# Two-layer attention and MoE block: the probability-times-values step of a head pair moved ahead of the next head's scores

### Which function is being tuned?

```python
x = x + 0.5 * _L0_ffn_ref(_layernorm(x), ffn_weight, rram_variation)
x = x + _L0_attn_ref(_layernorm(x), ...)          # the change is in here
x = x + 0.5 * _L0_ffn_ref(_layernorm(x), ffn_weight, rram_variation)
x = x + 0.5 * _L1_ffn_ref(_layernorm(x), ...)     # routed experts
x = x + _L1_attn_ref(_layernorm(x), ...)
x = x + 0.5 * _L1_ffn_ref(_layernorm(x), ...)
...
# inside _L0_attn_ref
scores = jnp.einsum('bhqd,bhkd->bhqk', q_full, k_full) * SCALE
scores = jnp.where(causal, scores, jnp.finfo(scores.dtype).min)
attn = jax.nn.softmax(scores.astype(jnp.float32), axis=-1).astype(v.dtype)
out = jnp.einsum('bhqk,bhkd->bhqd', attn, v)
return out.transpose(0, 2, 1, 3).reshape(b, s, NH * D_V) @ Wo.T
```

### What does the change do?

In the loops of TensorE, ScalarE and VectorE in `first`, `outputs` of the pair (n - 4) / 2 moves from the end of the even iterations to a place ahead of the work on head n: ahead of `scores(n)` on TensorE, of `exps(n)` on ScalarE and of `maxima(n)` on VectorE. No operation, buffer or semaphore is added or taken away.

```diff
@@ TensorE
             for n in range(END):
+                if n % 2 == 0 and 0 <= n - LAG < N:
+                    outputs((n - LAG) // 2)
                 if n < N:
                     scores(n)
                 if n + 2 < N:
                     project(n + 2)
-                if n % 2 == 0 and 0 <= n - LAG < N:
-                    outputs((n - LAG) // 2)
                 if n % 2 == 1 and 0 <= n - LAG - 1 < N:
                     add_output((n - LAG - 1) // 2)
```

### What does the profiler show before the change?

How to read it: one execution, slowest core, us unless ns; L and a number is a source line. 1 busy time by engine, 2 the same in 40 slices (tenths; PEclk the granted TensorE clock), 3 DMA queues, 4 the chain that set the end, 5 groups by cost and what they waited for, 6 DMA issues and landing times. The chain is left out here.

```text
span 1512.5 us, 28040 instructions
## 1 busy us (share of the span) xinstructions
PE 1130.2 (75%) x10132; PEld 789.4 (52%) x10132; DVE 1100.9 (73%) x2529; ACT 684.2 (45%) x1729; POOL 664.8 (44%) x899
## 2 busy tenths in 40 slices
PE   3898888888776426624898998999999999625640
PEld 2555555554443326522565665666666666525640
DVE  6598989998886546615898786878887778536625
ACT  2454555555443235513655544454555454225520
POOL 2254545546877107751433223345555432105770
PEclk8899999999997657866999999999999999958765
DMA  8198655765566079943775498667744434259958
GB/s 244 40 207 168 165 122 136 147 129 134 137 135 137 2 176 205 230 56 111 157 161 115 74 173 195 145 154 185 149 104 98 79 71 71 53 136 201 241 76 278
DMA packets 474030, 211.65 MB, mean 140 GB/s; under 512 B 352965, under 2 KB 471283, under 8 KB 473888
## 3 DMA queue, kind: packets, MB, share of 16 engines
q1 hardware_dynamic: 456848, 188.49, 56.9%
q0 software_dynamic: 14976, 20.81, 7.3%
q10 hardware_dynamic: 2064, 0.52, 0.2%
HBM read 74.04 MB, written 54.33 MB: 85 GB/s over the span
## 5 line engine op out<-in xcount | busy, mean ns | idle before, releaser
L915 ACT ACTIVATE p<-s_ps,nmax 128x512 f32<-128x512 f32 (+3 forms) x256 | 131.8, 526 | 171.8 <-DVE nmax L1072 171.8
L1842 ACT ACTIVATE p_<-s_ps_,nmax_ 128x512 f32<-128x512 f32 (+3 forms) x256 | 131.7, 526 | 117.3 <-DVE nmax_ L1927 115.8
L1392 POOL TENSOR_SCALAR p_hl<-p,rinv 128x512 f16<-128x512 f32 (+3 forms) x256 | 173.1, 676 | 22.1
L2124 POOL TENSOR_SCALAR p_hl_<-p_,rinv_ 128x512 f16<-128x512 f32 (+3 forms) x256 | 160.4, 626 | 22.1
L2122 POOL TENSOR_SCALAR rinv_s_<-rinv_ 128x4 f32<-128x4 f32 x64 | 14.9, 233 | 331.8 <-DVE rinv_ L1932 301.4
L1086 DVE SCALAR_TENSOR_TENSOR p_hl<-p,rinv_s,p_hl 128x512 f16<-128x512 f32 (+3 forms) x256 | 147.8, 627 | 17.1 <-POOL p_hl L1392 17.1
L811 PE MATMUL s_ps<-kT,qT 128*128 128x512 f16 (+3 forms) x768 | 141.0, 313 | 24.3 <-ACT p L915 22.6
L1941 DVE SCALAR_TENSOR_TENSOR p_hl_<-p_,rinv_s_,p_hl_ 128x512 f16<-128x512 f32 (+3 forms) x256 | 139.6, 567 | 7.0 <-POOL p_hl_ L2124 7.0
L1710 PE MATMUL s_ps_<-kTh,qT_ 128*128 128x512 f16 (+3 forms) x768 | 129.2, 299 | 7.0 <-DVE kTh L1921 7.0
L1724 PE MATMUL o_ps_<-pT,v 128*128 128x512 f16 (+3 forms) x768 | 116.3, 302 | 15.8 <-issue 11.1
L1072 DVE TENSOR_REDUCE nmax<-s_ps 128x1 f32<-128x512 f32 (+3 forms) x256 | 107.3, 477 | 8.1 <-PE s_ps L811 7.6
(11 more groups left out here) (277 smaller groups left out, 2532.1 us busy)
## 6 DMA issues: line engine op xcount, KB each, us to landing
sums<-blank_sums SPq DMA_DIRECT2D x32, 512.0 KB, 3.5
rows<-blank_rows SPq DMA_DIRECT2D x8, 1386.0 KB, 9.6
gu<-gupT SPq DMA_DIRECT2D x48, 192.0 KB
gu_<-gupT SPq DMA_DIRECT2D x48, 192.0 KB, 6.2
sums_sb<-sums SPq DMA_DIRECT2D x16, 512.0 KB, 5.9
y<-sums SPq DMA_DIRECT2D x16, 512.0 KB, 8.7
xs<-rows SPq DMA_DIRECT2D x12, 462.0 KB, 5.2
xs_<-rows SPq DMA_DIRECT2D x12, 462.0 KB, 5.3
```

Source lines behind the costliest of these rows:

```text
L915: act.activation(p_tile(n, i), s_ps[:, Q_AT[i]:Q_AT[i] + (i + 1) * P], ACT.Exp, bias=nmax[par][:, i:i + 1], accum_out=total[par][:, i:i + ...
L1392: pool.tensor_scalar(split_part(n, i, 0), p_tile(n, i), rinv[par][:, i:i + 1], P_SCALE, ALU.mult, ALU.mult).then_inc(hi_pool, 1)
L1842: act.activation(p[par][:, Q_AT[i]:Q_AT[i] + cols], s_ps[:, Q_AT[i]:Q_AT[i] + cols], ACT.Exp, bias=nmax[par][:, i:i + 1], accum_out=total[ ...
L2124: pool.tensor_scalar(split_part(n, i, 0), p[par][:, Q_AT[i]:Q_AT[i] + (i + 1) * P], rinv[par][:, i:i + 1], P_SCALE, ALU.mult, ALU.mult).th ...
```

### How long did it take before?

| | before |
|---|---|
| median of 3 runs | 1517.01 us (1514.23 to 1524.14) |
| profiled execution, its own time | 1514.23 us |
| its span | 1512.5 us |
| mean granted TensorE clock | 0.886 |
| PE / DVE / ACT / POOL busy | 1130.2 / 1100.9 / 684.2 / 664.8 us |

### Faster or slower?

Change in run time: +3.1%.

The changed kernel takes 1562.53 us (median of 4 runs, 1560.98 to 1572.04), the kernel before in the same comparison 1515.62 us. The ratio is 1.0312, with a 95% interval from 1.0254 to 1.0371. That is 47 us, where 20 were forecast.

The account below looks back on a forecast made before the run. The prediction took VectorE to bound the kernel where the change acts; new waits of 1.1 to 1.6 us less 0.7 us given back left 0.4 to 0.9 us for each of 32 pairs, about 20 us: 1537 us, between 1510 and 1568.

Parts of the forecast that it names:

- VectorE bounds the stage: Between 250 and 300 us VectorE was read as busy 49.57 of 50 us, TensorE 43.95, so VectorE sets the time.
- each new wait counts: With no work removed or added, time moves only through waits, and each new wait of VectorE counts in full.
- the data lands one more transpose's time, 1.7 us, after the queue's end: Transposes of the pair shown: queue ends at 269.32, landing estimated 6.76 / 4 = 1.7 us later, at 271.0.
- the handovers: Passing the product's result between TensorE, ScalarE and VectorE was put at some 0.3 us a pair.
- the new wait of each pair: VectorE's added waiting for the moved outputs, ahead of the maxima: 1.1 to 1.6 us for each pair.
- the sum: After landing at 271.0: 1.82 us TensorE, 0.62 ScalarE, 0.68 VectorE; maxima start at 274.1, not 272.59.
- one pair was taken for all 32: The net 0.4 to 0.9 us, from the pair at 262.56 to 274.1, was applied to each of 32 pairs.
- The give-back: Old VectorE waits that the new order would remove, before `oT` and for GpSimd, counted as 0.7 us a pair.
- the moved operation gave GpSimd time: VectorE would shed some of its 17.1 us of waits for GpSimd, as GpSimd gains time.
- old waits before `oT`: VectorE's 11.6 us of waits before 24 low parts of the output, taken as 0.5 us a pair.
- The way to a faster kernel: Transposes land before TensorE comes; half the old waits saved, scaled to 32 pairs, gives about 1496 us; faster by over 1%: 0.12.
- 28.7 us of old waits: VectorE's waits before `oT` and for GpSimd, 11.6 + 17.1 us in 22 pairs, most of which could be shed.

### Why the direction was right and the size too small

**The main cause, shown.** The product of a pair of heads now stands ahead of the next head's scores and maxima, and there its data, the four DMA transposes of the probabilities, has not landed yet. TensorE stands for it (88.4 us before the product's matmuls, 13.1 before the change), and VectorE, which bounds the stage, waits for `oT` 88.4 us in place of 18.0. With the same order but a product that reads data already landed, the kernel took 1509.3 us, 0.9964 of the kernel before; the old order with the same edit took 1508.1. So the late landing, with the lower clock that follows TensorE's stands, is the whole of the 47 us, and no cost of the order itself can be seen.

**That VectorE bounds the stage, and that each new wait counts, was right.** Its busy time is the same (1100.9 and 1099.4 us in all), the stage ends 51.4 us later, and its idle before `oT` grew by 70.4 us. VectorE's engine queue is a strict FIFO by the Trainium skill, "TensorE: Matmul & The Clock Gate", Architectural detail: the array is 16× 32×32, not 1× 128×128. The trace agrees: with ScalarE's and VectorE's part moved alone, the scores of a head started at 269.73 us, and its maxima, though the first scores had long been there, only at 277.88, right behind the `oT` that waited until 277.27. That kernel took 1587.0 us. With TensorE's part moved alone the wait turns up as 68.2 us before the maxima instead, and the kernel took 1549.1 us: either engine's new place is enough.

**That the data lands one more transpose's time, 1.7 us, after the queue's end was about right.** In the 27 pairs of the changed kernel in which TensorE stood, the product started 1.46 to 2.69 us after it, 1.55 in the median. Between TensorE, ScalarE and VectorE the handovers, put at some 0.3 us without a row, took 0.04 and 0.03 us in the pair at 266.88.

**The step that failed is the new wait of each pair, put at 1.1 to 1.6 us** from one pair's landing, product, copy and low part. It measured 88.4 / 32 = 2.8 us. Two things were missing from it.

First, the sum gave the product 1.82 us, its length in the old order. After a stand TensorE runs it slower. These are products of the changed kernel in its timeline, TensorE only:

```profile
240.84 1.82 PE L825 MATMUL o_ps<-pT_arena,c_nat 128*64 128x512 f16 x24
253.78 1.82 PE L825 MATMUL o_ps<-pT_arena,c_nat 128*64 128x512 f16 x24 [0.79 <-DMA pT_arena<-p_hl]
266.88 3.41 PE L825 MATMUL o_ps<-pT_arena,c_nat 128*64 128x512 f16 x24 [2.92 <-DMA pT_arena<-p_hl]
...
386.99 3.41 PE L825 MATMUL o_ps<-pT_arena,c_nat 128*64 128x512 f16 x24 [4.11 <-DMA pT_arena<-p_hl]
403.09 3.23 PE L825 MATMUL o_ps<-pT_arena,c_nat 128*64 128x512 f16 x24 [4.01 <-DMA pT_arena<-p_hl]
```

After no stand or a short one the product takes 1.82 us, after most of the longer ones 2.75 to 3.41. (At 465.79 it took 1.82 behind a stand of 3.68 us; at 341.81 it took 3.15, with 1 us of work between it and a stand of 5.21.) The busy time by engine of the changed kernel during the products at 253.78 and 266.88 (length, then PE, PEld, DVE, ACT, POOL, then the granted clock):

```profile
253.80:255.60 1.80, 1.80 (x25) 1.25 (x26) 1.80 (x7) 0.30 (x1) 1.69 (x3) 1.00 0.78 258
266.90:270.20 3.30, 3.30 (x24) 1.91 (x24) 2.52 (x11) 1.78 (x4) 1.33 (x4) 0.50 0.41 137
```

The second, behind 2.92 us of standing, ran at the lower of TensorE's two levels, 1.2 in place of 2.4 GHz. The mean granted clock from 250 to 300 us fell from 1.00 to 0.90. Over the stage the product's busy time rose from 62.3 to 87.8 us, 25.5 us or 0.8 us a pair. By the Trainium skill, "TensorE: Matmul & The Clock Gate", Part 1: The HAM clock gate (the "warmup" mystery), the gate falls back to half rate when the engine has been idle; the trace agrees, with 3.41 against 1.82 us. How much of the 47 us this slowdown carries, no median shows. With twelve filler matmuls ahead of the wait for the landing the product's busy time fell to 64.1 us, but the kernel took 1558.6 us: in 11 of the 32 pairs the fillers ended with the landing or after it, and VectorE's waits before `oT` rose there by 15.9 us. In the other 21 pairs they fell by 15.3 us. So some 15 us, a third of the loss, is an estimate of the lower clock's share, and the rest would be the landing itself.

Second, one pair was taken for all 32. It lies where VectorE is busiest; that fits a VectorE that comes late, with its side work, so that the data is early. The same wait elsewhere in the changed kernel, from the timeline of VectorE:

```profile
168.05 0.69 DVE L1091 SCALAR_TENSOR_TENSOR oT<-o_ps,oT 128x512 f16<-128x512 f32 x1 [5.94 <-ACT oT L922]
...
256.45 0.69 DVE L1091 SCALAR_TENSOR_TENSOR oT<-o_ps,oT 128x512 f16<-128x512 f32 x1 [0.52 <-ACT oT L922]
270.96 0.69 DVE L1091 SCALAR_TENSOR_TENSOR oT<-o_ps,oT 128x512 f16<-128x512 f32 x1 [1.50 <-ACT oT L922]
...
406.99 0.69 DVE L1091 SCALAR_TENSOR_TENSOR oT<-o_ps,oT 128x512 f16<-128x512 f32 x1 [4.05 <-ACT oT L922]
...
439.06 0.69 DVE L1091 SCALAR_TENSOR_TENSOR oT<-o_ps,oT 128x512 f16<-128x512 f32 x1 [6.29 <-ACT oT L922]
```

The seven pairs from 270 to 370 us wait 10.9 us, 1.6 each, the top of the forecast, and that agreement is in part luck: four of their products ran long, by 5.5 us in all, a term that the sum did not have. The seven from 370 to 470 us wait 21.1 us, 3.0 each, the thirteen before 270 us 2.7 each, and the last five 4.3 each. The product at 403.09 starts 2.4 us after its transposes left the queue (394.80 + 5.86), not 1.5. The trace of the kernel before told of it: from 250 to 300 us, where the forecast was read, VectorE was busy 49.57 of 50 us, from 400 to 450 us 44.73. And the product that was read started 4.1 us behind its transposes' end in the queue, while six of the last ten started less than 3 us behind it.

**The give-back, put at 0.7 us a pair, was about that size, but its mechanism was not the one named.** VectorE's idle before `p_hl` fell from 17.1 to 0.9 us, 0.5 us a pair. That was not because the moved operation gave GpSimd time: in the new order with landed data this idle stands at 15.9 us. It went away because VectorE was held up elsewhere. The other part was read as 0.5 us a pair of old waits before `oT`, but a single pair, the last, had 9.1 of the 18.0 us, and it still waits 9.3 us after the change. Together, the waits before `oT` grew by 70.4 us and those before `p_hl` fell by 16.2; all listed waits of VectorE up to the last low part of `oT` went from 76.2 to 128.9 us. These 52.7 us more, with 1.4 us less of work, are the 51.4 us by which the stage ends later.

**The way to a faster kernel needed data that lands before TensorE comes.** Even with such data the new order took 1509.3 us, against 1496 forecast for that case and 1508.1 in the old order: the idle that the move was to fill wasn't filled (14.3 us before `oT` and 15.9 before `p_hl` stayed). Of the 28.7 us of old waits that this forecast drew on, 9.1 stood before the last pair alone; and it spread them over 22 pairs, where the rows for `oT` cover 24.

### What carries over to other kernels?

Before an operation is moved ahead in a software pipeline, take the time from its slowest input (here a DMA issued an iteration and a half earlier) to the new place, for pairs in every part of the loop and not only in the busiest one; here the wait per pair was 1.6 us in one part and 3.0 in the next. An operation whose data is late holds up every in-order engine that has it ahead of the bottleneck's work; moving it on one engine alone (1549 and 1587 us here) doesn't avoid that. And a stand of TensorE can cost more than its length, as the work right behind it may run at the lower clock (25.5 us of longer products here).

### What did the runs show of the hardware that was not expected?

- The same 24 matmuls of the product took 1.82 us or up to 3.41 us in one kernel, mostly as TensorE had just been working or had stood for some microseconds.
- The scaling of the probabilities on GpSimd (256 operations of the same shapes) took 173.1 us before and 152.7 us after the change, 676 and 597 ns in the mean. It was shorter in every kernel in which VectorE stood more (597 to 612 ns in the mean) than in those where it did not (668 to 677 ns); nothing here tests why.
- The start of the product followed the end of the queue's work on the transposes by 1.5 us at 266.88 and by 2.4 us at 403.09; over the 27 pairs that stood, by 1.46 to 2.69 us.
